# A 16-head attention over half as many keys, rewritten as one stage: stacks of 25 fp32r rows, scores made twice, keys-by-queries exponentials

### Which function is being tuned?

```python
def _L1_attn_ref(x, q_w, q_b, k_w, k_b, v_w, v_b, conv_w, conv_b, out_w, out_b):
    # 16 heads of 8; REDUCTION = 2
    q = x @ q_w.T + q_b
    xd = conv over the tokens, 3 taps, stride 2, one filter for each of the 128 channels, + conv_b
    k = xd @ k_w.T + k_b                      # 256 keys
    v = xd @ v_w.T + v_b
    ...
    att = jnp.einsum('bhnd,bhmd->bhnm', q, k) / sqrt(8)
    att = jax.nn.softmax(att, axis=-1)
    out = jnp.einsum('bhnm,bhmd->bhnd', att, v)
    return out @ out_w.T + out_b
...
x = x + _L1_attn_ref(_layernorm(x, axis=-1), ...)
```

### What does the change do?

The two stages become one, attn1, and the third loses its work on the sums. Parts of q and k are two fp32r words (high and low); a stack has three products of eight rows, and a 25th row: minus the maximum beside the queries, ones beside the keys. Four heads have their stacks on 32 partitions each, so that 24 DMAs load half a batch. Each step x makes scores of two heads and half the queries only for their maxima. A half batch's maxima (8 heads) are turned into rows by TensorE, copied by ScalarE, and put into the stacks by eight DMAs. Twelve steps later the scores are made again with the keys on the partitions and the 25th row included; their exponentials go straight into the product with v, whose weights have a column of ones for the sums. The taps of the convolution are folded into weights, scale into the query weights. Sums are spread by a product with d_spread, inverted on VectorE and applied on GpSimd, per half batch. The fold for the next attention moves into steps 0 to 4. The order of the DMA queue is written out: stores and loads of batches 0 and 1, maxima 0, then stores 2 and 3, and loads between further maxima. The first exponential waits for all stores, since the parts lie in its tile.

```diff
-def attn1_project(nc, k):
+def attn1(nc, k):
...
+        TERMS, ROWS, MAX_ROW = 3, 25, 24
+        Q_PARTS, K_PARTS = (0, 1, 0), (0, 0, 1)
+        STEPS, HALVES, LAG, E_RING = 16 * B, 2 * B, 12, 6
+        S_SLOTS, T_BANKS, T_FIRST, SUMMED = 2, 3, 4, 7
+        x_padded = m.sb("x_padded", [P, B, S + 1])
...
+        tap_w = m.sb("tap_w", [P, 4, D])
+        ones_row = m.sb("ones_row", [4, NK])
+        q_stack, k_stack = m.sb("q_stack", [P, B, 4, S], F32R), m.sb("k_stack", [P, B, 4, NK], F32R)
+        v_wide = m.sb("v_wide", [P, B, NK // P, H, 32])
+        e = m.sb("e", [P, E_RING, 2, S])
+        stack_words = (q_stack[:, :, :, :].bitcast(F32), k_stack[:, :, :, :].bitcast(F32))
+        halves = e[:, :, :, :].rearrange("p w s t -> p (w s t)").bitcast(F32R)
+        q_parts = halves[:, 0:2 * B * S].rearrange("p (b c t) -> p b c t", b=B, c=2)
+        k_parts = halves[:, 2 * B * S:2 * B * (S + NK)].rearrange("p (b c t) -> p b c t", b=B, c=2)
+        minus_max = m.sb("minus_max", [P, HALVES, QT, 8])
+        max_rows = m.sb("max_rows", [8, 2, S], F32R)
+        inverse = m.sb("inverse", [P, 2, S])
...
+        def t_step(w):
+            return w // 16, w // 4 % 4, w // 2 % 2, 2 * (w % 2)
...
+        def s_bank(use):
+            return 2 * (use % S_SLOTS)
+        def t_bank(use):
+            return T_FIRST + use % T_BANKS
...
         def _(sp):
...
+            def store(b):
+                for ready, i, parts, width in (("q_low", 0, q_parts, S), ("k_low", 1, k_parts, NK)):
+                    sp.wait_ge(sem[ready], b + 1)
+                    for c in range(2):
+                        sp.dma_start(k.scratch[i, b, c, :, 0:width], parts[:, b, c, :].bitcast(F32)).then_inc(stored[b], 16)
+            def load(b, i):
+                sp.wait_ge(stored[b], 64)
+                for s, (stack, parts, width) in enumerate(((stack_words[0], Q_PARTS, S), (stack_words[1], K_PARTS, NK))):
+                    for j in range(4):
+                        for term in range(TERMS):
+                            rows = slice(32 * j + HD * term, 32 * j + HD * term + HD)
+                            src = k.scratch[s, b, parts[term], :, 0:width].rearrange("(g j d) t -> j d g t", g=4, j=4)
+                            sp.dma_start(stack[rows, b, 2 * i:2 * i + 2, :],
+                                         src[j, :, 2 * i:2 * i + 2, :]).then_inc(loaded[b][i], 16)
+            def load_maxima(hf):
+                b, i = hf // 2, hf % 2
+                sp.wait_ge(sem["t_taken"], m_use[hf] + 1)
+                for head in range(8):
+                    row_at, g = 32 * (head // 2) + MAX_ROW, 2 * i + head % 2
+                    sp.dma_start(stack_words[0][row_at:row_at + 1, b, g, :],
+                                 max_rows[head:head + 1, i, :].bitcast(F32)).then_inc(sem["max_loaded"], 16)
+            sp.wait_ge(sem["ones_set"], 1)
+            for j in range(4):
+                row_at = 32 * j + MAX_ROW
+                sp.dma_start(stack_words[1][row_at:row_at + 1, :, :, :].rearrange("p b g t -> p (b g) t"),
+                             ones_row[j:j + 1, :].unsqueeze(1).broadcast_to([1, 4 * B, NK])
+                             ).then_inc(sem["ones_loaded"], 16)
+            for b in range(2):
+                store(b)
+                load(b, 0)
+                load(b, 1)
+            load_maxima(0)
+            store(2)
+            store(3)
+            load(2, 0)
+            load_maxima(1)
+            load(2, 1)
+            load_maxima(2)
+            load(3, 0)
+            load_maxima(3)
+            load(3, 1)
+            for hf in range(4, HALVES):
+                load_maxima(hf)
...
+            def maximum(x):
+                pair, use = x // 2, s_use[x]
+                hf, at = pair // 4, 4 * (pair % 2) + pair // 2 % 2
+                dve.wait_ge(sem["s_filled"], use + 1)
+                out = minus_max[:, hf, 2 * (x % 2):2 * (x % 2) + 2, at:at + 3:2].rearrange("p q s -> p s q")
+                src = k.ps[:, s_bank(use):s_bank(use) + 2, :].rearrange("p s (q t) -> p s q t", t=NK)
+                dve.tensor_reduce(out, src, AX_X, ALU.max, negate=True).then_inc(sem["s_taken"], 1)
+            def invert(hf):
+                use = n_use[hf]
+                dve.wait_ge(sem["s_filled"], use + 1)
+                if hf >= 2:
+                    dve.wait_ge(sem["inverted"], hf - 1)
+                dve.reciprocal(inverse[:, hf % 2, :], k.ps[:, s_bank(use), :]).then_inc(sem["s_taken"], 1)
+            norm_statistics(dve, n, k.x, 0)
...
+            for x in range(STEPS + LAG):
+                if x < STEPS:
+                    maximum(x)
+                w = x - LAG
+                if w % 8 == 4 and w >= 12:
+                    invert(w // 8 - 1)
+            invert(HALVES - 1)
...
+            def scores(x):
+                pair, use = x // 2, s_use[x]
+                b, g, first = pair // 8, pair // 2 % 4, 2 * (pair % 2)
+                if x % 8 == 0:
+                    pe.wait_ge(loaded[b][g // 2], LOADED)
+                if use >= S_SLOTS:
+                    pe.wait_ge(sem["s_taken"], use - S_SLOTS + 1)
+                for i in range(2):
+                    q = 2 * (x % 2) + i
+                    for s in range(2):
+                        rows = slice(32 * (first + s), 32 * (first + s) + HD * TERMS)
+                        last = pe.matmul(k.ps[:, s_bank(use) + s, i * NK:(i + 1) * NK],
+                                         q_stack[rows, b, g, q * P:(q + 1) * P], k_stack[rows, b, g, :],
+                                         start=True, stop=True)
+                last.then_inc(sem["s_filled"], 1)
+            def turn_maxima(hf):
+                use = m_use[hf]
+                pe.wait_ge(sem["s_taken"], s_use[8 * hf + 7] + 1)
+                if use >= T_BANKS:
+                    pe.wait_ge(sem["t_taken"], use - T_BANKS + 1)
+                for q in range(QT):
+                    last = pe.transpose(k.ps[0:8, t_bank(use), q * P:(q + 1) * P], minus_max[:, hf, q, :], k.ident[:, :])
+                last.then_inc(sem["t_filled"], 1)
+            def turned_scores(w):
+                b, g, t, first = t_step(w)
+                if w == 0:
+                    pe.wait_ge(sem["ones_loaded"], 64)
+                if w % 8 == 0:
+                    pe.wait_ge(sem["max_loaded"], 128 * (w // 8 + 1))
+                for s in range(2):
+                    use = t_use[w] + s
+                    if use >= T_BANKS:
+                        pe.wait_ge(sem["t_taken"], use - T_BANKS + 1)
+                    rows = slice(32 * (first + s), 32 * (first + s) + ROWS)
+                    pe.matmul(k.ps[:, t_bank(use), :], k_stack[rows, b, g, t * P:(t + 1) * P], q_stack[rows, b, g, :],
+                              start=True, stop=True).then_inc(sem["t_filled"], 1)
+            def attend(w):
+                b, g, t, _ = t_step(w)
+                pe.wait_ge(sem["t_taken"], t_use[w + 1] + 2)
+                if w == 0:
+                    pe.wait_ge(sem["v_ones"], 4)
+                    pe.wait_ge(sem["v_taken"], B)
+                if w % 8 == 0 and w:
+                    pe.wait_ge(sem["att_copied"], w // 8)
+                for j in range(4):
+                    last = pe.matmul(k.ps[32 * j:32 * j + 32, SUMMED, :], v_wide[:, b, t, 4 * g + j, :],
+                                     e[:, (w + j // 2) % E_RING, j % 2, :], start=(w % 8 == 0), stop=(w % 8 == 6))
+                last.then_inc(sem["attended"], 1)
+            def denominators(hf):
+                use = n_use[hf]
+                pe.wait_ge(sem["att_copied"], hf + 1)
+                pe.wait_ge(sem["s_taken"], use - S_SLOTS + 1)
+                pe.matmul(k.ps[:, s_bank(use), :], weight(k, "d_spread"), k.attended[:, hf % 2, hf // 2, :], start=True,
+                          stop=True).then_inc(sem["s_filled"], 1)
+            for b in range(B):
+                turn(b)
+                project(b)
+            pe.wait_ge(sem["v_taken"], B)
             pe.wait_ge(k.w_loaded["e"], 16)
-            for bank, left, right in ((4, "e_qT", "e_kT"), (6, "e_vT", "e_o")):
-                for g in range(2):
-                    for j in range(4):
-                        h = slice((4 * g + j) * D, (4 * g + j + 1) * D)
...
+            for x in range(STEPS + LAG):
+                w = x - LAG
+                if x < STEPS:
+                    scores(x)
+                if x < 4:
+                    fold(x)
+                if x == 4:
+                    fold_biases()
+                if x % 8 == 1 and 9 <= x < 9 + 8 * HALVES:
+                    if x == 9:
+                        pe.wait_ge(sem["fold_taken"], 6)
+                    turn_maxima(x // 8 - 1)
+                if w >= 0:
+                    turned_scores(w)
+                if w % 2 == 1 and w >= 3:
+                    attend(w - 3)
+                if w % 8 == 4 and w >= 12:
+                    denominators(w // 8 - 1)
+            attend(STEPS - 2)
```

(259 more changed lines are left out.)

276 lines of the change are left out of this document (34 added, 242 removed).

### What did one profiled run look like?

The page is one execution under the profiler, slowest core; times in us unless marked ns, Lnnn a source line. Parts: engine busy times, 40 slices in busy tenths (PEclk is TensorE's granted clock), DMA queues, the critical chain, the costliest instruction groups (busy, mean ns, idle before and its releaser), DMA issues. The chain is left out here.

```text
span 1163.5 us, 17812 instructions
## 1 busy us (share of the span) xinstructions
PE 981.9 (84%) x5380; PEld 753.3 (65%) x5380; DVE 842.9 (72%) x1761; ACT 776.2 (67%) x2013; POOL 364.5 (31%) x484
## 2 busy tenths in 40 slices
PE   6899998565998258888637999999999996499997
PEld 3566665554886145555425888888888885278886
DVE  6899998764668458888895777777777775646665
ACT  5999999163664269999535767666776664256664
POOL 5300000411776210000243332232223223067774
PEclk9655555678997679999867999999999997699999
DMA  9000000001420462220000000000000000054442
GB/s 352 13 1 1 1 1 1 1 1 58 160 82 1 73 91 30 25 27 0 0 1 0 1 1 2 1 2 1 2 1 1 1 1 1 8 165 132 127 130 65
DMA packets 33452, 45.35 MB, mean 39 GB/s; under 512 B 6187, under 2 KB 20063, under 8 KB 32991
## 3 DMA queue, kind: packets, MB, share of 16 engines
q1 hardware_dynamic: 33375, 44.41, 14.6%
HBM read 40.46 MB, written 3.93 MB: 38 GB/s over the span
## 5 line engine op out<-in xcount | busy, mean ns | idle before, releaser
L1602 POOL TENSOR_SCALAR e_probs<-e_probs,e_inverse 128x589 f32<-128x589 f32 x128 | 97.4, 761 | 244.8 <-DVE e_inverse L1767 244.8
L554 ACT ACTIVATE banks<-banks,a_minus_max 128x512 f32<-128x512 f32 x256 | 171.1, 1277 | 4.3 <-DVE a_minus_max L442 4.3
L442 DVE TENSOR_REDUCE a_minus_max<-banks 128x2 f32<-128x1024 f32 x128 | 156.2, 1224 | 18.6 <-PE banks L466 8.0
L554 ACT ACTIVATION_READ_ACCUMULATOR banks<-banks,a_minus_max 128x1 f32 x256 | 152.2, 824 | 0.0
L1710 ACT ACTIVATE e_probs<-e_probs,e_minus_max 128x589 f32<-128x589 f32 x128 | 101.3, 792 | 38.4 <-DVE e_probs L1776 38.4
L1400 ACT ACTIVATE dh_probs<-banks,dh_minus_max 128x256 f32<-128x256 f32 x256 | 117.8, 476 | 5.3 <-DVE dh_minus_max L1366 4.5
L1776 DVE TENSOR_SCALAR_CACHE_REDUCE e_probs<-banks,l1b_row_shift 128x589 f32<-128x589 f32 x128 | 105.7, 826 | 10.8 <-PE banks L1610 10.1
L1786 DVE TENSOR_TENSOR e_turned_low<-banks,e_turned_high 128x512 fp32r<-128x512 f32 x128 | 87.9, 687 | 31.1 <-ACT e_turned_high L1720 31.1
L1720 ACT CAST e_turned_high<-banks 128x512 fp32r<-128x512 f32 x128 | 74.8, 584 | 48.8 <-PE banks L1642 48.7
L1366 DVE TENSOR_REDUCE dh_minus_max<-banks 128x1024 f32 (+1 forms) x64 | 78.1, 1222 | 39.2 <-PE banks L1292 37.6
L466 PE MATMUL banks<-a_k_high,a_head_high 32*128 32x512 f32 x256 | 98.4, 770 | 4.8 <-ACT banks L554 2.5
(11 more groups left out here) (350 smaller groups left out, 2613.2 us busy)
## 6 DMA issues: line engine op xcount, KB each, us to landing
f_route_wide<-route_scratch SPq DMA_DIRECT2D x128, 128.0 KB, 3.0
c_route_wide<-route_scratch SPq DMA_DIRECT2D x64, 128.0 KB, 3.0
k_w_f<-in_w SPq DMA_DIRECT2D x1, 3280.0 KB, 20.5
d_q_stack<-split_scratch SPq DMA_DIRECT2D x24, 128.0 KB
k_w_de<-in_w SPq DMA_DIRECT2D x1, 2048.0 KB, 13.2
l_w_abc<-in_w SPq DMA_DIRECT2D x1, 1736.0 KB, 7.7
split_scratch<-d_split_parts SPq DMA_DIRECT2D x4, 384.0 KB, 6.3
d_k_stack<-split_scratch SPq DMA_DIRECT2D x24, 64.0 KB
```

The lines of the kernel that those rows point to most:

```text
L442: dve.tensor_reduce(minus_max[:, i, :], k.ps[:, 2 * slot:2 * slot + 2, :], AX_X, ALU.max, negate=True).then_inc(sem["max_ready"], 1)
L554: last = act.activation(k.ps[:, 2 * slot + side, :], k.ps[:, 2 * slot + side, :], ACT.Exp, bias=minus_max[:, i, side:side + 1], accum_out= ...
L1602: pool.tensor_scalar(at, at, inverse[:, s % 4:s % 4 + 1], 1.0, ALU.mult, ALU.mult).then_inc(sem["normed"], 1)
```

### What were the times without the change?

| what | before |
|---|---|
| measured, median | 1168.84 us |
| profiled execution, its own time | 1165.32 us |
| its span | 1163.5 us |
| mean granted clock of TensorE | 0.852 |
| busy: TensorE, VectorE, ScalarE | 981.9, 842.9, 776.2 us |
| input of the stage complete | 357.4 us |
| projections and splits end, stacks awaited | 392.9 us |
| first scores; heads end | 412.9; 571.4 us |
| first addition of the result | 585.17 us |

### What happened to the run time?

The kernel now needs 1.2% more time.

The kernel became slower by 1.2%: 1181.94 us, the median of four runs, against 1167.27 before (with a fourth run there as well), a ratio of 1.0115 (95% interval 1.0083 to 1.0147). The profiled execution took 1176.19 us with a span of 1174.4 and is the shortest of the four; its mean granted clock of TensorE is 0.801, where the profiled execution before had 0.852.

A forecast was written before the change was run, and what follows sets the result against it. VectorE was to bound the new stage: 448 plus 44 steps of 1.6 and a drain of 12 at 1.25 make 533, a tail of about 8 gives 541, 44 us earlier; 1168.8 - 44 gives about 1125 us, 8 in 10 between 1093 and 1152.

The forecast's parts named there:

- TensorE at the full clock: New attention stage: TensorE needs about 9.5 us per eight steps at the full clock, less than VectorE.
- the other case: New stage at half clock: TensorE 19 us per eight steps, 2.5 per step, about 1181 us; slower given 0.08.
- 1.6 per step: New stage's steps: VectorE's maxima and eight reciprocals, about 105 us in all, set the pace.
- the 44 steps: From the second row of maxima at about 448, 44 steps of 1.6 us before the drain.
- the last twelve steps: Drain at the end of the new stage: 12 steps at 1.25 us, ending at 533.
- the tail: After the drain: reciprocal, multiplication, output product and media norm take about 8 us, result added at about 541.

### Why was the prediction wrong?

**The main cause of the slowdown is TensorE's clock.** In the new stage the granted clock is 0.50 (1.2 GHz) from about 400 to 550 us, while the engine runs 24-row and 25-row products between products with v; before, it was 1.00 from 440 us to the end of the heads. A product with v of the same shape went from 1.06 to 1.94 us, TensorE was 98% busy (19.68 of 20 us), and eight steps took 20.3 us. With 128-row products in place of the 24-row and 25-row ones the clock was 1.00, eight steps took 15.8 us and the kernel 1149.5 us, faster than before; with half the columns at the half clock eight steps took 15.5 us and the kernel 1143.25. Both shorten the way from the first exponential to the result from 166.4 us to about 136.7. These 30 us are twice the loss of 14.7 us in the medians: with half the columns the kernel took about 24 us less than before (1167.27 - 1143.25), with all of them at the half clock it took more.

The Trainium skill's page "TensorE: Matmul & The Clock Gate", section "What's actually happening", says that the gate's default is the throttled clock and that activity releases it. The clock did rise to 1.00 under 50 products of 128 rows put ahead of the steps; but an engine that the trace shows 98% busy stayed at 0.50 for 100 us, so being busy in the records was not enough. Which property of the narrow products holds the clock down was not isolated: one 128-row product more per step left it at 0.50, and the run with 128-row products changed the rows of the score products and their time (four took 0.63 us where four 24-row ones took 0.50) together.

**The step that failed: TensorE at the full clock.** The prediction put TensorE at 9.5 us per eight steps "at the full clock", less than VectorE, and so took 1.6 us per step, bound by VectorE. It named the other case, since the first attention, also of 32-row products, ran at 0.5, and worked out 19 us per eight steps (20 with waits), the result at 597 and 1181 us; measured were 20.3, 592.2 and 1181.94. But its sum and its range (1093 to 1152) left that case out, and it gave a slower kernel a chance of 0.08. In the kernel before, the first attention was the only stage of products as low as the new ones, and from 60 to 200 us TensorE was busy there for 139.35 of 140 us at a clock of 0.50:

```profile
60.00:200.00 140.00, 139.35 (x626) 87.05 (x624) 128.15 (x106) 140.00 (x423) 0.00 (x0) 0.50 0.00 1
```

That 1181 came to within 1 us is in part luck: in the traced execution the addition came 4.8 us earlier than the 597 of this working, and that execution took 1176.19.

**The second step that failed: 1.6 per step even with TensorE's time out of the way.** It added up VectorE's own work, 12.8 us per eight steps. With TensorE's time halved, eight steps take 15.5, and the way from first exponential to result is 136.7 us against 107 forecast (434 to 541). Of these 30 us, 15 lie in the 44 steps from the second half batch's first exponentials to the last maximum (444.7 to 530.2, 85.5 us against 70.4), 8.5 in the last twelve steps, which have no maxima (23.5 against 15), nearly 5 in the tail from the start of the last reciprocal to the addition (12.7 against about 8), and 1 ahead of them. In 55 us of the middle part VectorE waited 11.2 us for scores, TensorE's loads waited 10.9 us for maxima and 6.0 us for the row of maxima from the DMA; in the last twelve steps they waited 8.7 us for exponentials to free a bank. These are hand-overs that a sum of one engine's work leaves out. The 5 us of the tail have a place of their own in the changed kernel:

```profile
584.86 4.96 POOL L1455 TENSOR_TENSOR k_x<-k_x,k_rows 128x512 f32<-128x512 f32 x4 [0.70 <-SPq L1437]
589.78 2.12 POOL L179 TENSOR_TENSOR e_media_rstd<-e_media_var_eps,k_minus_half 77x1 f32<-77x1 f32 x4
...
590.37 0.34 DVE L207 TENSOR_SCALAR e_media_normed<-k_media,e_media_mean_var,e_media_rstd 77x128 f32<-77x128 f32 x1 [3.37 <-POOL e_media_rstd L179]
```

VectorE's addition of the result stands in program order behind the media norm, which waits for GpSimd, and GpSimd first adds a bias to the residual for 4.96 us. Before, the same additions took 4.92 us from 572.08 on, beside the reciprocals and transposes that the change took away.

**What held.** First scores came at 388.6 (387 forecast). One load's issue with its gap was 0.34 us (0.36), a reciprocal of 512 columns 3.36 us (3.4), a maximum 1217 ns (1.22 us). The start was better than forecast: first exponentials at 425.8 instead of 434, since a store of 256 KB landed in 2.4 us, not over 6. The spreading and turning of the inverses did leave the tail; one product of 1.12 us spreads the sums instead.

**Outside the stage.** Of the 10.9 us between the two spans, 7.0 are there when the result is added, 6.0 at the last residual addition ahead of the second mixture of experts (975.73 against 969.72), and 4.9 appear in that stage, whose code is unchanged. Its clock in stretches of 10 us, from 986 and from 980 us, was 0.50, 0.79, 0.55, 0.60, 0.92, 0.74 after and 0.67, 0.84, 0.50, 0.66, 0.85, 0.98 before. From the addition of the result to the end of the span, all of it unchanged code, it took 578.3 us before and 582.2 after, but 575.1, 576.2, 579.2 and 579.4 in the four runs with the new stage varied. So nothing shows that the change is behind these few microseconds.

### What carries over to other kernels?

Before a sum takes TensorE's products at the full clock, find a stage of the same kernel whose products have about the same number of rows, and read its granted clock; if it is 0.5, price the new stage at that and look which engine then ends last. A busy TensorE with a clock of 0.5 and idle neighbours is the sign, and a product of unchanged shape in two traces (1.06 against 1.94 us here) shows what the clock costs. A run with half the columns then tells whether TensorE's time is the bound. Work that one engine has per step is a floor, not a pace: here, with two slots between two engines, eight steps took a fifth more than that engine's work (15.5 against 12.8 us).

### What was not expected?

More work for TensorE shortened the kernel: products of 128 rows, four of which took 0.63 us where four of 24 rows took 0.50, took 32 us off. And a clock that was at 1.00 when the steps began, after 50 wide products, was at 0.66 in the next 10 us, 0.79 in the following, and 0.50 from there on, with TensorE busy in 9.97, 7.91 and 10.00 us of each 10.
